# The blended row's product goes to SBUF, and hands its PSUM bank on before the sum

### What is the reference?

```python
center = einsum('nchw,oc->nohw', feature, w_center)
step = relu(einsum('nchw,oc->nohw', feature, w_step))
prob = sigmoid(einsum('nchw,oc->nohw', feature, w_prob))
offset = transpose(center * step, (0, 2, 3, 1))
th = minimum(round(gh + offset[..., 0]), h - 1)
tw = minimum(round(gw + offset[..., 1]), w - 1)
tgt = mod((th * w + tw).reshape(n, h * w).astype(int32), h * w)
sample = vmap(lambda idx: grid_flat.at[idx].set(grid_flat))(tgt)
sampled = grid_sample_bilinear(feature, normalized(sample))
proped = sampled * prob + feature * (1 - prob)
return feature * prob + proped * (1 - prob)
```

### Which lines change?

VectorE's product is written over the gate in its SBUF buffer instead of over the sum in PSUM, and the sum reads it from there. With the product done nothing reads the bank any more, so TensorE's next write to it waits for the product (s_mix) and no longer for the sum (s_y). The gate buffer is in use until the sum is done, so ScalarE's copy into it, two rows on, waits for the sum (s_y) and no longer for the product (s_mix).

```diff
                         dve.wait_ge(s_sxp, done)
                         dve.wait_ge(s_gcopy, done)
-                        V.tensor_tensor(d, d, g, ALU.mult).then_inc(s_mix, 1)
+                        V.tensor_tensor(g, d, g, ALU.mult).then_inc(s_mix, 1)
                         dve.wait_ge(s_mix, done)
-                        V.tensor_tensor(y, y, d, ALU.add).then_inc(s_y, 1)
+                        V.tensor_tensor(y, y, g, ALU.add).then_inc(s_y, 1)
...
                         rowed[0] = R + 1
                         if m >= SB:
-                            pe.wait_ge(s_y, R - SB + 1)
+                            pe.wait_ge(s_mix, R - SB + 1)
...
                     def spread_gate(t, r):
                         R = (u_mix * TILES + t) * BROWS + r
                         if t * BROWS + r >= 2:
-                            act.wait_ge(s_mix, R - 1)
+                            act.wait_ge(s_y, R - 1)
                         act.wait_ge(s_gate, R + 1)
```

### What did one profiled run look like?

How to read it: one execution, slowest core, us unless ns; L and a number is a source line. 1 busy time by engine, 2 the same in 40 slices (tenths; PEclk the granted TensorE clock), 3 DMA queues, 4 the chain that set the end, 5 groups by cost and what they waited for, 6 DMA issues and landing times. The chain is left out here.

```text
span 7605.6 us, 92048 instructions
## 1 busy us (share of the span) xinstructions
PE 5073.5 (67%) x26404; PEld 2919.5 (38%) x26404; DVE 5284.8 (69%) x12387; ACT 3000.2 (39%) x5830; POOL 4104.1 (54%) x8124
## 2 busy tenths in 40 slices
PE   5653554345664676568956666679957646788888
PEld 3432332223443444345634334335533322344344
DVE  7538576266766643767788963778889964677777
ACT  3442222222232333222302323667705646555665
POOL 6657653446363454454505435765515436677777
PEclk8876776678887898779988878889978878889999
DMA  7985667566586888666715678766605566777777
GB/s 278 350 327 178 210 219 232 180 211 239 180 269 193 275 297 275 212 226 217 256 52 197 226 240 273 210 205 191 191 29 167 168 152 204 226 245 253 258 258 230
DMA packets 543222, 1672.98 MB, mean 220 GB/s; under 512 B 125182, under 2 KB 180339, under 8 KB 501012
## 3 DMA queue, kind: packets, MB, share of 16 engines
q1 hardware_dynamic: 223708, 827.34, 34.6%
q10 hardware_dynamic: 254552, 763.42, 26.8%
q0 software_dynamic: 64480, 76.57, 5.5%
HBM read 949.39 MB, written 727.71 MB: 221 GB/s over the span
## 5 line engine op out<-in xcount | busy, mean ns | idle before, releaser
L1103 DVE TENSOR_TENSOR ps<-ps,arena 128x400 f32<-128x400 f32 x1600 | 927.8, 580 | 1545.3 <-ACT arena L1416 549.1
L1416 ACT ACTIVATE arena<-ps 128x400 f32<-128x400 f32 x1600 | 800.8, 501 | 2847.0 <-PE ps L1271 1175.1
L1049 POOL TENSOR_TENSOR arena<-arena 128x32 f32<-128x32 f32 (+8 forms) x3013 | 950.6, 359 | 1706.3 <-PE ps L1312 1693.9
L1278 PE MATMUL ps<-arena,minus 128*128 128x400 f32 x3200 | 1520.3, 560 | 96.9 <-DVE arena L1105 96.6
L1326 PE MATMUL ps<-ident,arena 128*128 128x128 f32 x5000 | 899.0, 327 | 808.3 <-ACT arena L1390 476.5
L1249 POOL DMA_INDIRECT arena<-table,gidx x800 | 877.7, 1097 | 720.0 <-PE ps L1295 482.5
L1390 ACT ACTIVATE arena<-ps 128x512 f32<-128x512 f32 (+1 forms) x1400 | 734.1, 551 | 1142.6 <-PE ps L1326 601.6
L1295 PE MATMUL ps<-arena 128*64 128x400 f32 x3200 | 784.4, 570 | 582.3 <-ACT arena L1430 277.3
L1326 PEld LDWEIGHTS ps<-ident,arena 128*128 128x128 f32 x5000 | 733.4, 203 | 992.6 <-ACT arena L1390 563.0
L1286 PEld LDWEIGHTS ps<-ident,arena 100*128 100x128 f32 x6400 | 773.7, 151 | 723.0 <-issue 542.8
L1271 PE MATMUL ps<-arena,halves 128*128 128x400 bf16 x1600 | 588.4, 368 | 600.7 <-ACT arena L1416 389.7
(11 more groups left out here) (214 smaller groups left out, 6112.6 us busy)
## 6 DMA issues: line engine op xcount, KB each, us to landing
arena<-x SPq DMA_DIRECT2D x200, 1600.0 KB, 11.1
arena<-table SPq DMA_DIRECT2D x400, 800.0 KB
table<-arena ACTq DMA_DIRECT2D x400, 512.0 KB, 4.7
y<-arena ACTq DMA_DIRECT2D x200, 800.0 KB, 10.8
arena<-y SPq DMA_DIRECT2D x100, 1600.0 KB, 13.5
out<-arena ACTq DMA_DIRECT2D x200, 800.0 KB, 9.2
table<-arena ACTq DMA_DIRECT2D x200, 576.0 KB, 10.8
conv<-arena ACTq DMA_DIRECT2D x800, 31.2 KB
```

What stands on the lines that cost most here:

```text
L1049: last = E.tensor_tensor(tmp[:, :, at:at + size], cols[:, :, y + to:end + to:step], cols[:, :, y:end:step], ALU.subtract)
L1103: V.tensor_tensor(d, d, g, ALU.mult).then_inc(s_mix, 1)
L1278: nc.tensor.matmul(ps[:, sums(r), 0:W], minus[:, :], tile(t)[:, r * W:(r + 1) * W], start=True, stop=False)
L1416: nc.scalar.activation(gate[r % 2], ps[:, 6 + r % GB, 0:W], ACT.Copy).then_inc(s_gcopy, 1)
```

### How fast was the old version?

| | |
|---|---|
| Time, median of 3 | 7610.69 us (7596.61 to 7612.82) |
| Profiled execution | 7607.24 us, span 7605.6 us |
| TensorE matmul | 5073.5 us busy (67%) |
| TensorE weight load | 2919.5 us (38%) |
| VectorE | 5284.8 us (69%) |
| ScalarE | 3000.2 us (39%) |
| GpSimd | 4104.1 us (54%) |
| Mean granted clock of TensorE | 0.83 |
| Chain that ended last | GpSimd 9%, issue 3%, TensorE 1%, DMA 1% of the span |
| Line 1249, GpSimd's gathers in that chain | 9% of the span |

### What did the forecast say?

VectorE's product and sum do not set the pace alone: VectorE idles before the product, and the last sweep hangs on GpSimd's gathers. Pair 0, TensorE -12, ScalarE +4: 7,611 - 8 = 7,603 us, range 7,565 to 7,635 us.

### Did it help?

Change in run time: +0.30%.

The kernel with the change took 7,621.59 us (median of 25 runs, 7,604.67 to 7,643.59) against 7,597.3 us before (25 runs): a ratio of 1.0030, 95% interval 1.0022 to 1.0038. It is slower by 24 us. A ratio in this text is estimated from the single runs of a kernel and of the kernel before timed beside it, slow executions left out, so it need not be the quotient of the two medians; where the two say different things, both are given.

The account below looks back on a forecast made before the run.

Parts of the forecast that it names:

- The pair stays at 1.15 us: nothing gained: VectorE's product and sum: product falls to 0.571 us, all-SBUF sum takes 0.580 us, so 0 us for the pair.
- TensorE's earlier start: TensorE's subtracting matmul starts after the product, 0.61 us sooner; at most 48 us for 78 waits, put at -12 us.
- the gate matmul and a late VectorE stand behind: Why much of TensorE's 48 us won't arrive: gate matmul waits for ScalarE's copy in four sweeps; elsewhere VectorE is late with index work.
- ScalarE's later gate copy: ScalarE's copy waits for the sum, each of 101 waits growing by 0.6 us; a few evacuations pushed back, about +4 us.
- the strongest way to a slower kernel: In-order ScalarE passes 39 to 101 delays of 0.61 us (24 to 62 us) to evacuations and one-hot tiles: 7,645 us.

### Why was the prediction wrong?

The prediction said 7,603 us, faster by 8 us and within 0.2%. The kernel is slower by 24 us, 0.30% (0.22 to 0.38%): inside the stated range, on the other side.

- **The main cause** is the place of the product. With the product in SBUF, VectorE's sum reads both its inputs from SBUF, and it and GpSimd's instructions that read SBUF hold each other up. With that part alone (in three of the four sweeps that mix rows nothing else changed, in the fourth the later gate copy too) the kernel was 0.36% slower (0.21 to 0.52%; 7,614.08 against 7,597.45 us by the medians), which covers the measured loss. In the trace the sums rose from 571 to 612 ns in the mean and to 2.06 us at most, and GpSimd's busy time rose by 206 us for the same instructions, most of all for those that overlap a sum.
- **The step that failed** was "The pair stays at 1.15 us: nothing gained", which put the place of the product at 0 us in the sum. It cost about 24 us, and the product and the sum together took 1.18 us in the mean. The step took the sum's new price from a group of 20 instructions at 580 ns, all with SBUF inputs, as if a duration belonged to an instruction alone. The sum's median of 576 ns bears that price out. What it left out is the other engine: GpSimd was busy 54% of the span before, and nothing in the prediction asked what a second SBUF input does to it and what it does to the sum. The Trainium skill, "SBUF — State Buffer", section "Who interferes with whom", has the rule that a VectorE instruction with two SBUF inputs contends with a GpSimd instruction that reads SBUF. The prediction's own sum, without this term, came out at 8 us faster; that the measured time still lies in the stated range is owed to the range's width.
- **TensorE's earlier start**, put at -12 us (a quarter of 78 waits for the sum, 0.61 us each), was worth nothing measurable: with TensorE's wait put back on the sum the kernel had a ratio of 1.0029 (1.0017 to 1.0041) to the kernel before, with the early start 1.0030 (1.0022 to 1.0038). These intervals leave room for some 11 us either way (an estimate). The subtracting matmul's waits did shrink, from 207.1 to 180.2 us, but neither difference in time shows it. The reason given in the prediction (the gate matmul and a late VectorE stand behind) is in line with this and was not tested by itself.
- **ScalarE's later gate copy**, put at +4 us and named as the strongest way to a slower kernel (7,645 us), cost nothing: with that wait alone the kernel took 7,587.51 us against 7,597.45 (ratio 0.9989, at most 1.0000), though 413 copies waited for the sum.
- **Which sweeps.** With the change made only in the last two of the four mixing sweeps, where GpSimd only issues gathers, the kernel was 0.21% slower (0.10 to 0.32%), 16 us. The profiles split the loss about in halves. In the last two sweeps the mean length is 11.7 us more with the product in SBUF than in PSUM (5.3 and 6.4 us). In the first two it is 11.4 us more, nearly all of it in the first (1,491 to 1,502 us in seven profiled kernels with the product in PSUM there, 1,503 to 1,513 us in four with it in SBUF) and 1.7 us, within the scatter, in the second. Yet the sums of 2 us beside GpSimd's tensor operations are in both of these, and GpSimd is busy about 90 us longer in each. So neither engine's added time has a fixed price. GpSimd has slack there: it waited 1,306 us for TensorE's convolutions (line 1312) in these two sweeps before, and 1,174 us after.
- **Which way.** In the last sweep it is not VectorE's own longer time. The product got shorter by what the sum lost (460 us for both, before and after), VectorE was busy 1.0 us longer in all, and the sweep took 5.5 us more (six profiled kernels with the product in PSUM 1,071 to 1,084 us, five with it in SBUF 1,083 to 1,087 us). GpSimd's gathers lead the chain that ended last there (9% of the whole span; the chain reaches back only to the start of this sweep), and they got about 8 us longer (837.9 to 845.6 us). So GpSimd held up is the likelier way in that sweep. In the third sweep VectorE and GpSimd were busy 11.0 and 11.9 us longer, the sweep took 10.2 us more, and nothing here separates the two; for the first sweep the way is open as well. Adding time to one engine at a time did not decide it: a memset of 64 columns after each sum kept VectorE busy 44 us longer and changed the time by 0.02% (-0.09 to 0.14%), 25 us of memsets on GpSimd ahead of the gathers changed it by 0.14% (0.03 to 0.26%), and by the medians the two kernels took the same (7,598.52 and 7,598.62 us). The memsets on VectorE were also spread evenly, while the hold-ups of the sum come in lumps of up to 1.5 us, which no run priced.

### What carries over to other kernels?

When an edit moves an operand of a VectorE instruction between PSUM and SBUF, count its SBUF inputs before and after, and look at what GpSimd does beside it: the price can fall on both engines and shows as a tail in the durations (compare the maximum with the median) and as busy time of an engine whose code did not change. A product kept in PSUM can be cheaper than one in SBUF although it holds a bank longer, as it was here by about 24 us. And compare the length and the busy times stage by stage: here the totals pointed at the stages with the long sums, and half of the loss lay elsewhere. A semaphore wait made earlier or later is not priced by a count of waits: here over a hundred more gate copies came to wait for the sum, TensorE waited 27 us less, and neither shows in the time.

### What did the runs show of the hardware?

- A VectorE sum of 128 x 400 with one input in PSUM took 570 to 574 ns in all 1,600 cases, whatever GpSimd did; with both in SBUF it took 574 ns at least, about 610 ns in the rows shown where a gather of GpSimd started with it (648 ns at most in the two gathering sweeps), and 2.06 us where a GpSimd tensor operation had started just before. The page "SBUF — State Buffer" of the Trainium skill, section "Who interferes with whom", reports a probe in which a VectorE tensor_tensor did not stall a DMA, and infers that the writing of descriptors needs another port interface than it takes; here the gathers' instructions on GpSimd got 1 to 1.5% longer (1,097 to 1,113 ns, 1,047 to 1,057 ns in the mean).
- A short VectorE memset after the sum added little: 3,200 of them of one column, 59 ns each by their own rows, added 32 us to VectorE's busy time, and 1,600 of 64 columns, 112 ns each, added 44 us.
